# The first floor of each batch as a relu on ScalarE, and a new order on VectorE

**Profiler page.** How to read it: one execution, slowest core, us unless ns; L and a number is a source line. 1 busy time by engine, 2 the same in 40 slices (tenths; PEclk the granted TensorE clock), 3 DMA queues, 4 the chain that set the end, 5 groups by cost and what they waited for, 6 DMA issues and landing times. The chain is left out here.

```text
span 920.7 us, 16797 instructions
## 1 busy us (share of the span) xinstructions
PE 627.9 (68%) x5242; PEld 500.4 (54%) x5242; DVE 738.9 (80%) x2346; ACT 591.7 (64%) x879; POOL 589.8 (64%) x1092
## 2 busy tenths in 40 slices
PE   2653148878878978878888878879981710688850
PEld 1331016657657757766666657657870700687850
DVE  5569898989999999999999998988647530178882
ACT  3554597797897797797797797796335200156551
POOL 5384466877877877877877877854136157027675
PEclk9887559999999999999999999998995555699995
DMA  8222001113112112113113112111200042555500
GB/s 255 89 46 46 0 10 38 24 24 48 24 25 47 25 24 48 24 24 48 24 25 47 24 25 47 25 24 43 78 1 0 1 156 106 181 165 155 170 22 22
DMA packets 90631, 50.80 MB, mean 55 GB/s; under 512 B 69403, under 2 KB 82078, under 8 KB 90544
## 3 DMA queue, kind: packets, MB, share of 16 engines
q1 hardware_dynamic: 87728, 43.31, 19.9%
q0 software_dynamic: 2816, 6.43, 1.9%
HBM read 21.12 MB, written 12.35 MB: 36 GB/s over the span
## 5 line engine op out<-in xcount | busy, mean ns | idle before, releaser
L1578 DVE SCALAR_TENSOR_TENSOR za<-za,acb 128x256 f32<-128x256 f32 (+1 forms) x512 | 201.6, 458 | 1.9 <-POOL acb L608 1.9
L1589 DVE CUSTOM_DVE_ANT_0 za<-score,za 128x256 f32<-128x256 f32 (+1 forms) x512 | 148.2, 352 | 3.1 <-DVE za L1578 1.3
L850 PE MATMUL score<-opd 32*128 32x256 f16 (+1 forms) x1024 | 79.4, 254 | 82.7 <-DVE zb L1556 80.7
L931 PE MATMUL yps<-pt,vone 128*72 128x128 f32 x1024 | 134.5, 289 | 0.0
L931 PEld LDWEIGHTS yps<-pt,vone 128*72 128x72 f32 x1024 | 122.1, 152 | 8.5 <-issue 4.5
L1556 DVE TENSOR_SCALAR zb<-score 128x1024 f32<-128x1024 f32 x96 | 113.6, 1215 | 14.8 <-PE score L850 14.8
L909 PE MATMUL tra<-ident,za 128*128 128x128 f32 x768 | 120.8, 282 | 0.0
L649 POOL TENSOR_TENSOR za<-za,zb 128x1024 f32<-128x1024 f32 x32 | 75.0, 2366 | 59.5 <-DVE za L1578 32.4
L1284 ACT ACTIVATE zb<-zb 128x1024 f32<-128x1024 f32 x96 | 101.5, 1057 | 3.1
L904 PE MATMUL tra<-mrow,pick 128*128 128x256 bf16 (+1 forms) x512 | 76.0, 253 | 39.7 <-ACT pt L1254 16.5
L1247 ACT ACTIVATE za<-za 128x1024 f32<-128x1024 f32 x96 | 101.5, 1062 | 0.0
(11 more groups left out here) (235 smaller groups left out, 1350.3 us busy)
## 6 DMA issues: line engine op xcount, KB each, us to landing
za<-in_w SPq DMA_DIRECT2D x40, 256.0 KB, 4.0
rows_d<-za SPq DMA_DIRECT2D x1, 5280.0 KB, 21.4
za<-rows_d SPq DMA_DIRECT2D x10, 528.0 KB, 3.8
out_x<-zb,za POOLq DMA_INDIRECT x40, 2.6
xin<-in_x SPq DMA_DIRECT2D x1, 512.0 KB, 5.1
opd<-stk SPq DMA_TRANSPOSE x32, 4.2
rows_d<-big,zb POOLq DMA_INDIRECT x32, 2.4
big<-in_wo SPq DMA_DIRECT2D x1, 256.0 KB
```

The costliest lines, as they stand in the source:

```text
L850: last = nc.tensor.matmul(bank2[:, col:col + width], opd[32 * r:32 * r + 32, par, kind, 0, tt, g, :], opd[32 * r:32 * r + 32, par, kind, 1 ...
L931: last = nc.tensor.matmul(yps[0:YW, col:col + P], vflat[:, par, t, first:first + YW], weights_of(b, k)[:, n, :], start=(k == 0 and n == 0) ...
L1578: last = V.scalar_tensor_tensor(v, v, acb[:, par, tt * H + h:tt * H + h + 1], v, ALU.mult, ALU.mult)
L1589: last = V.tensor_tensor_reduce(out=v, in0=bank2[:, col:col + width], in1=v, scale=1.0, scalar=-3.0e38, op0=ALU.add, op1=ALU.max, accum_ou ...
```

**Timings so far.**

| | before |
|---|---|
| median of 3 runs | 920.53 us (918.46 to 930.64) |
| profiled execution | 922.43 us, span 920.7 us |
| VectorE (DVE) busy | 738.9 us, 80% |
| TensorE (PE) busy | 627.9 us, 68% |
| ScalarE (ACT) busy | 591.7 us, 64% |
| GpSimd (POOL) busy | 589.8 us, 64% |
| the 96 floors on VectorE | 113.6 us busy, mean 1215 ns |
| the 192 root passes on ScalarE | 201.6 us busy, means 1043 and 1057 ns |

**Task.**

```python
inner = -einsum(q_hyp[..., :1], k_hyp[..., :1]) + einsum(q_hyp[..., 1:], k_hyp[..., 1:])
mdot = jnp.maximum(-inner, 1.0 + 1e-06)
dist = jnp.arccosh(mdot)
scores_hyper = -(dist * dist) / curv_k
scores = (1.0 - alpha) * scores_euclid + alpha * scores_hyper
scores = jnp.where(causal[None, None], scores, -jnp.inf)
attn = jax.nn.softmax(scores, axis=-1) * spike_mask
y = jnp.einsum('bhts,bhsd->bhtd', attn, v)
```

**Change tried.** ScalarE computes the first floor of a batch as relu(x - M_MIN x 256), reading `score[0]`, ahead of its roots. That leaves w short by the constant M_MIN - 1, which the biases of the two roots of chunk 0 add back, from three small constants in `edge`. VectorE floors chunks 1 to 5 alone. The semaphore `wa_ok` counts ScalarE's floors, and `w_ok` now counts five of VectorE's per batch. TensorE makes the second floor's products ahead of the turn of chunk 4, and VectorE normalises batch s - 2 after the last mix and not before it.

```diff
--- before.py
+++ after.py
@@ -52,6 +52,7 @@
     CHUNKS = [(0, (0, 1), (0, 1, 2, 3)), (0, (2, 3), (0, 1, 2, 3)), (1, (0, 1), (0, 1)),
               (1, (2, 3), (0, 1)), (1, (0, 1), (2, 3)), (1, (2, 3), (2, 3))]
     NC_ = len(CHUNKS)
+    LEAST = (M_MIN - 1.0) * HS * HS
     HALVES = 2 * NC_
     ZP = 2
     ZV = NC_ - ZP
@@ -115,6 +116,7 @@
         identb = sb("identb", [P, P], BF16)
         maskb = sb("maskb", [P, P], BF16)
         sc1 = sb("sc1", [P, 4])
+        edge = sb("edge", [P, 3])
         mu = sb("mu", [P, NT])
         var = sb("var", [P, NT])
         tmp = sb("tmp", [P, 2, NT])
@@ -281,6 +283,8 @@
         opd_ok = sem("opd_ok")
         m_ps = sem("m_ps")
         w_ok = sem("w_ok")
+        wa_ok = sem("wa_ok")
+        edge_ok = sem("edge_ok")
         s1_ok = sem("s1_ok")
         s_ok = sem("s_ok")
         z_ok = sem("z_ok")
@@ -869,7 +873,10 @@
                 if free is not None:
                     at, (used, n) = free
                     if used == "floor":
-                        pe.wait_ge(w_ok, at * NC_ + n + 1)
+                        if n == 0:
+                            pe.wait_ge(wa_ok, at + 1)
+                        else:
+                            pe.wait_ge(w_ok, at * (NC_ - 1) + n)
                     else:
                         pe.wait_ge(sc_ok, (at - 1) * NC_ + n + 1)
                 if kind == "floor":
@@ -1008,8 +1015,8 @@
                     turn(b, bpar, 3)
                     produce(s + 1, 1 - par, build, True, 0, free=(s, users[-2]))
                     turn_max(b, bpar, 4)
+                    produce(s + 1, 1 - par, build, True, 1, free=(s, users[-1]))
                     turn(b, bpar, 4)
-                    produce(s + 1, 1 - par, build, True, 1, free=(s, users[-1]))
                     turn_max(b, bpar, 5)
                     return
                 elif work:
@@ -1277,11 +1284,21 @@
                     for c in range(NC_):
                         if has_two:
                             act.wait_ge(t_ps, (s - 2) * HALVES + 2 * c + 2)
-                        act.wait_ge(w_ok, s * NC_ + c + 1)
-                        nc.scalar.activation(za[:, par, c, :], zb[:, c, :], ACT.Sqrt,
+                        low, high = 0.0, 1.0
+                        if c == 0:
+                            act.wait_ge(m_ps, s * NC_ + 1)
+                            if has_prev:
+                                act.wait_ge(zp_ok, (s - 1) * ZP + 1)
+                            nc.scalar.activation(zb[:, 0, :], score[0][:, :], ACT.Relu,
+                                                 bias=edge[:, 0:1]).then_inc(wa_ok, 1)
+                            act.wait_ge(wa_ok, s + 1)
+                            low, high = edge[:, 1:2], edge[:, 2:3]
+                        else:
+                            act.wait_ge(w_ok, s * (NC_ - 1) + c)
+                        nc.scalar.activation(za[:, par, c, :], zb[:, c, :], ACT.Sqrt, bias=low,
                                              scale=0.5 / (HS * HS)).then_inc(s1_ok, 1)
                         act.wait_ge(s1_ok, s * NC_ + c + 1)
-                        nc.scalar.activation(zb[:, c, :], zb[:, c, :], ACT.Sqrt, bias=1.0,
+                        nc.scalar.activation(zb[:, c, :], zb[:, c, :], ACT.Sqrt, bias=high,
                                              scale=0.5 / (HS * HS)).then_inc(s_ok, 1)
                     nc.scalar.preload_act_table_set("natural_log_exp_and_others")
                 if not work:
@@ -1319,6 +1336,7 @@
 
             time_root(2)
             act.wait_ge(xs_zero, 16)
+            act.wait_ge(edge_ok, 3)
             steps(act, step)
 
 
@@ -1523,6 +1541,9 @@
                                 ALU.mult).then_inc(fac_ok, 1)
                 dve.wait_ge(fac_ok, part + 1)
 
+            V.memset(edge[:, 0:1], -M_MIN * HS * HS).then_inc(edge_ok, 1)
+            V.memset(edge[:, 1:2], 0.5 * LEAST / (HS * HS)).then_inc(edge_ok, 1)
+            V.memset(edge[:, 2:3], 1.0 + 0.5 * LEAST / (HS * HS)).then_inc(edge_ok, 1)
             lengths(0)
             minkowski(0)
             factors(0)
@@ -1619,7 +1640,6 @@
                     def top(c):
                         score_of(b, bpar, c, score[c % 2])
 
-                    low(0)
                     low(1)
                     square(b, bpar, 0)
                     low(2)
@@ -1640,13 +1660,14 @@
                     top(4)
                     square(b, bpar, 5)
                     add_roots(s, par, 5)
+                    top(5)
                     if has_two:
                         normalise(s - 2)
-                    top(5)
                     return
                 for pos, (kind, c) in enumerate(items(has_prev, work)):
                     if kind == "floor":
-                        floor(s, c, score[pos % 2], has_prev)
+                        if c > 0:
+                            floor(s, c, score[pos % 2], has_prev)
                     else:
                         square(b, bpar, c)
                         score_of(b, bpar, c, score[pos % 2])
```

**After the run.** Run time went up by 3.9%.

The kernel with the change took 957.03 us (median of 4 runs, 956.78 to 962.12), the kernel before 919.7 us (median of 4 runs, 918.46 to 930.64): 1.0389 times as long by the means of the runs, with a 95% interval from 1.0315 to 1.0462. The forecast was 908 us. The trace after is of the execution of 962.12 us, the longest of them, so its span is some 5 us above what the median would have.

A forecast was written before the change was run, and what follows sets the result against it. The prediction took VectorE's work per batch as the bound: 1.17 - 0.2 = 0.97 us saved in each of 15 batches, 14.5 us, less about 2 us, so 920.5 - 12.5 = 908 us, range 901 to 921.

The forecast's parts named there:

- VectorE bounds the kernel; its work per batch sets the pace: From 200 to 306 us VectorE, busy 104.60 of 106 us, sets the pace; one floor less is worth 1.17 us per batch.
- ScalarE's spare time, 16 of 106 us, holds the relu: From 200 to 306 us, ScalarE's idle time holds on average the added floor, about one 1024-wide pass of 1.06 us.
- The relu runs ahead of the table load and takes about 1.06 us: On ScalarE, free at 429.69 us, the relu runs before the table load and ends at 430.75 us.
- The third floor waits only 0.1 to 0.2 us: On VectorE, ready at 431.3 us, the third floor waits 0.1 to 0.2 us for products ending near 431.4 us.
- The roots end 1.06 us later, against exponentials with idle time ahead of them: On ScalarE, after the relu, the roots end 1.06 us later, but the exponentials behind them have idle time ahead.
- the later transposes and fill and drain: Deduction over the whole kernel, about 2 us, from the 14.5 us gained in 15 batches.
- The way to a slower time named beforehand: ScalarE's table load lands ahead of the relu; the third floor waits about 1.5 us, each batch loses 0.3 us: about 925 us.

**Why the prediction was wrong.**

**The main cause.** A batch of this kernel lasts as long as a ring of ScalarE and TensorE: ScalarE's last exponentials, table load, twelve roots, table load and first exponentials, without a gap; then TensorE's turns (the transposes that bring a chunk's scores into `tra` for the exponentials) and multiplies by the values; then ScalarE again. The ring was 34.2 to 34.4 us before, wherever the clock was full at its own matmuls. The relu added 1.13 us to it, and the biases of two roots 0.2 us. TensorE, left idle for 3.3 us ahead of the turn of chunk 0, made the turn and part of the multiply behind it at half clock, some 2 us more: 37.55 us a batch and 957.03 us in all. The kernel before with one more ScalarE pass of 1.06 us at this place, and nothing else changed, took 959.39 us against 916.43 us. The kernel after with TensorE's wait filled with 12 matmuls took 932.78 us: of some 40 us, about 24 are the clock, and most of the other 16 the relu.

**"VectorE bounds the kernel; its work per batch sets the pace": wrong, and the first step to fail.** It rested on VectorE being busy 104.60 of 106 us. That was true of the busy share and false as a bound: with one floor of each batch cut to 64 columns and nothing given to ScalarE, the batch stayed at 34.2 us, and the shortest execution was 915.54 us beside 914.7 us of the kernel before, where 902 us would have followed. VectorE was nearly as full as a batch is long, but the ring set that length, and it doesn't show in a busy share. It was to be seen in the timeline: ScalarE without a gap from one batch's last logarithms through all roots, and TensorE's turn of chunk 0 waiting for it, by 0.42 us.

**"ScalarE's spare time, 16 of 106 us, holds the relu": wrong.** That spare time lies ahead of the evacuations of the maxima (four waits of 0.40 to 1.68 us in the batch before that was looked at), where ScalarE waits for TensorE further round the same ring. A wait of one member of a ring for the other isn't slack.

**"The relu runs ahead of the table load and takes about 1.06 us": right.** It started 1.13 us ahead of the load and took 1.11 us, with no load of its own. This agrees with the Trainium skill, "ScalarE: Activation LUTs", section "Table sets: the hidden batching unit", by which relu is in every table set. The two roots with their bias in `edge` took 1.15 us for 1.06, which agrees with the same page's "What ACT_TABLE_LOAD costs": about 93 ns for each per-partition operand.

**"The third floor waits only 0.1 to 0.2 us": wrong in size, and not the cause.** The products were ready 1.8 us after ScalarE came free for the relu, as forecast (1.7), but VectorE, forecast to come 1.6 us after that moment, came 0.8 us ahead of it, and waited 2.63 us. But with the relu put ahead of the last logarithm, which cut TensorE's wait for it from 3.07 to 1.70 us, the kernel took 961.27 us. So the waits of VectorE follow from the longer batch and don't cause it.

**"The roots end 1.06 us later, against exponentials with idle time ahead of them": the step that cost the forecast its sign.** In the kernel before, these exponentials had no idle time ahead of them (table load at 443.32, evacuation at 444.71, exponentials at 445.01), and the turn followed at once. The relu went into the batch at its full length, where the sum had put it at nothing; and the forecast had no term for TensorE's clock.

**The change of order was priced, with "the later transposes and fill and drain", at about 2 us: wrong.** On the kernel before, the two moves alone (TensorE's second products ahead of the turn of chunk 4, VectorE's normalising after the last mix) gave 941.0 us against 917.29 us, by the same low clock. They let TensorE run through its products without its small waits for VectorE, and so gave it one long wait instead.

**The way to a slower time named beforehand**, a table load ahead of the relu, did not come. The slowdown had another mechanism, and 957.03 us lies far above the top of the range, 921 us.

**The clock.** Of thirteen batches before, seven had their low stretch ahead of the turn (0.60 from 440 to 444 us in one of them), where TensorE had time to lose, and two had none; these nine are 34.2 to 34.4 us long. Four had it at the turn or just behind, and are 35.5 to 36.9 us long. After the change it lies at the turn or just behind it in all thirteen (0.50 from 474.4 to 477 us). The Trainium skill, "TensorE: Matmul & The Clock Gate", section "HAM oscillation — how this bites in real kernels", describes a TensorE that waits in each iteration and starts each time at the low clock; the trace after agrees for eleven of the thirteen turns, with a wait on ScalarE in place of a DMA; in the first two the turn still ran at full clock, and the low stretch began behind it.

**What to carry to other kernels.**

When one engine is 99% busy, look for a second limit before moving its work: follow one batch round and add up the pieces between two engines that take turns; if they sum to the batch, work put into either piece costs its full length, however idle its engine is on average (here 15.96 + 18.23 = 34.19 us). Ask of every change where TensorE's idle time gathers: several short waits off the ring can cost nothing, and one long wait just ahead of the ring's own matmuls costs them at half clock. A cheap test of either is one dummy pass on the engine that is to receive the work, or a few dummy matmuls in the wait.

**What the runs showed of the hardware that was not expected.**

- A shorter wait didn't keep the clock. With a root of ScalarE cut from 1024 to 64 columns in the kernel after, TensorE's wait in one batch was 2.4 us for 3.3. The clock still fell, and the low stretch then reached further into the work: the multiply behind took 3.49 us for 2.72. So taking 0.9 us of ScalarE out of 14 batches won 7.3 us and not 13.
- The length of the wait alone doesn't say whether the clock falls. In the kernel before, two batches that follow one another both had a wait of 2.37 us ahead of the turn. In the first the transposes ran at the low clock (four in 1.06 us) and the batch took 35.52 us, in the second at the full clock (0.61 us), and it took 34.19. What decides between the two stays open.
- The low clock can move from batch to batch with nothing changed. The kernel before has batches of 34.2 us and, late in its trace, of 35.8, 36.9 and 35.5 us (table loads at 498.37, 534.13, 571.00 and 606.54); its times spread from 914.7 to 933.38 us. That the two go together in its other runs was not traced.
- A low clock off the ring cost nothing to speak of. In the batch after that was looked at, TensorE also ran at 0.52 from 458.3 to 461.4 us, behind its wait of 3.07 us for the relu, and ScalarE's piece of the ring took 16.16 us: the 15.96 us of before and the 0.2 us of the biases. In the kernel before, the batches with the low stretch ahead of the turn were at most 0.2 us longer than those without one.
- Adding work to TensorE made the kernel after faster by 24 us: 12 matmuls, 2.84 us a batch, in a place where it would have stood idle for 3.3 us.
